# Two gather stages on GpSimd: an unrolled program becomes a loop with copied indices

## The chip, the cores and the metric

The kernel runs on one core of one Trainium2 chip. The metric is device time in microseconds (us), the median of several executions.

## What is computed

Two graph layers, each followed by a mixture of experts, over 6250 nodes of 256 features and 206,250 edges sorted by destination. The change touches the parts that go over the edges:

```python
# first graph layer (GCN)
h = x @ W.T
msgs = norm[:, None] * h[src]
out = jax.ops.segment_sum(msgs, dst, num_segments=n)
...
# second graph layer (GAT), 4 heads
e = jax.nn.leaky_relu(al_src[src] + al_dst[dst], NEG_SLOPE)
emax = jax.ops.segment_max(e, dst, num_segments=n)
ee = jnp.exp(e - emax[dst])
denom = jax.ops.segment_sum(ee, dst, num_segments=n)
alpha = ee / (denom[dst] + 1e-16)
msg = h[src] * alpha[:, :, None]
out = jax.ops.segment_sum(msg, dst, num_segments=n)
```

## The kernel before

The program is a row of phases, each a block in which the engines run side by side; a phase ends with a barrier. The setup phase cuts the edges into steps: a step holds 4 x 128 edges (T = 4 tiles of 128) that belong to one block of 128 destination nodes. There are STEPS4 = 452 steps, which are 113 trips of R = 4. For every step the tables `edges[0]` to `edges[3]` hold four columns each: the source node, the destination within the block, and two masks. `edges[0]`, the source, is int32 and the others are float; ScalarE (ACT) writes them all in setup. Both edge phases read the sources from `edges[0]`.

The GCN phase (`gcn_steps_phase`, L465 to L538) works a step like this. GpSimd (POOL) issues four indirect DMAs (L489). Each takes 128 rows of 1 KB from the table in DRAM, named by one column of `edges[0]`, into one of four row buffers, `rows[r]`. VectorE (DVE) makes four one-hot matrices (L502). TensorE (PE) multiplies them with the rows into PSUM (L527), and DVE adds the sum to the accumulator of its block (L510). POOL's program is written out for all 452 steps with constant addresses and thresholds. Before the first gather of a step it waits for `sums_ready`, which says that the product of four steps earlier has been computed, so that the buffer is free. That wait rides on the gather instruction itself. PE and DVE run loops of 113 trips. ACT has nothing to do in this phase.

The GAT phase (`gat_steps_phase`, L1033 to L1347) has the same gathers (L1102, rows of 1040 bytes) behind a wait for `slots_free`, which PE counts up after the sums of a step (L1315). The other engines do more: PE turns the scores of the next step (L1282, the first reader of the gathered rows) and its one-hots (L1290), spreads maxima to the edges (L1301, L1308), and sums (L1315) in halves between these; DVE has a chain of small operations; ACT copies and takes exponentials, with `begins` (L1240) the first of a step. PE sums step n while it works on step n + 1 and reads the rows of step n + 4 at the start of the step after next: between the release of a buffer and its next use lies about one step of PE. ACT, PE and DVE write out the first and the last trip and loop over the rest.

In the trace, register, branch and semaphore instructions stand under the name of an engine's sequencer (POOLq, DVEq); an index scatter of the same kind as the gathers, with a register move ahead of each, is issued 49 times in the route phase (L1624).

## Time and profile before

| | us |
|---|---|
| median of 3 runs | 8762.16 |
| the 3 runs | 8696.67, 8762.16, 8844.06 |
| the profiled execution | 8844.06, span 8842.3 |
| GCN step phase in it | 2280 |
| GAT step phase in it | 3826 |
| PE busy | 6784.3 (77%) |
| VectorE busy | 4331.3 (49%) |
| GpSimd busy | 3589.3 (41%) |
| ScalarE busy | 1278.1 (14%) |

Times are those of one profiled execution. "Busy" leaves out register, branch and semaphore instructions. A gather's busy time on GpSimd is not the time of the transfer: the views give the time from issue to landing by itself. The granted clock is a share of 2.4 GHz: 0.50 is 1.2 GHz.

### The profile page before, as it was taken

To read this page: it belongs to the slowest core of one execution; us is meant where nothing else is said; L and a number is where in the kernel's file an instruction comes from. 1 tells how busy PE (TensorE), PEld (TensorE's weight loads), DVE (VectorE), ACT (ScalarE), POOL (GpSimd) and SP (SyncE) were. 2 spreads that over 40 slices of the span, in tenths; PEclk is the share of its full clock that TensorE was granted. 3 is DMA by queue.
4 is the path that set the end of the run, shared out by engine and by line. 5 is a ranking of instruction groups with operands and counts; after the bars stand their busy time and mean duration, and the time that the engine had idled before them with its cause. 6 is when DMAs were issued, how large, how long until landed. Compare 5 with 4: busy or idle time off the path is not lost. (4 is left out here: it accounts for less than half of the span.)

```text
span 8842.3 us, 110804 instructions
## 1 busy us (share of the span) xinstructions
PE 6784.3 (77%) x27673; PEld 5300.0 (60%) x27673; DVE 4331.3 (49%) x16357; ACT 1278.1 (14%) x4334; POOL 3589.3 (41%) x3827
## 2 busy tenths in 40 slices
PE   3455555555556777769999999999999999972596
PEld 2334344343335666657777777777777777752364
DVE  8822222222223555554665555555555555556234
ACT  0000000000001333323111111111111111111121
POOL 0077777777772000002444444444444444420202
PEclk5677777777777888877655555555555555555798
DMA  2033333333331000003222222222222222220222
GB/s 81 24 104 105 104 105 105 105 105 105 105 105 55 0 0 0 0 8 96 69 66 63 62 63 62 63 63 63 63 62 63 62 63 62 63 67 4 78 74 87
DMA packets 264356, 581.12 MB, mean 66 GB/s; under 512 B 66160, under 2 KB 142768, under 8 KB 264164
## 3 DMA queue, kind: packets, MB, share of 16 engines
q0 software_dynamic: 178912, 491.51, 20.2%
q1 hardware_dynamic: 85380, 88.95, 3.1%
q8 instruction: 17, 0.28, 0.0%
q14 instruction: 47, 0.39, 0.0%
HBM read 532.43 MB, written 49.20 MB: 66 GB/s over the span
## 5 line engine op out<-in xcount | busy, mean ns | idle before, releaser
L1102 POOL DMA_INDIRECT gat_steps_rows<-table,edges x1808 | 1713.2, 948 | 2265.6 <-PE gat_steps_sum_ps L1315 1673.9
L489 POOL DMA_INDIRECT gcn_steps_rows<-table,edges x1808 | 1715.7, 949 | 983.3 <-issue 528.8
L527 PE MATMUL gcn_steps_sum_ps<-gcn_steps_rows,gcn_steps_onehot 128*128 128x256 f32 x3616 | 1321.4, 529 | 956.1 <-DVE gcn_steps_onehot L502 523.0
L1315 PE MATMUL gat_steps_sum_ps<-gat_steps_rows,gat_steps_onehot 128*128 128x260 f32 x3616 | 1852.1, 637 | 0.0
L527 PEld LDWEIGHTS gcn_steps_sum_ps<-gcn_steps_rows,gcn_steps_onehot 128*128 128x128 f32 x3616 | 902.1, 261 | 1375.1 <-DVE gcn_steps_onehot L502 711.5
L1315 PEld LDWEIGHTS gat_steps_sum_ps<-gat_steps_rows,gat_steps_onehot 128*128 128x128 f32 x3616 | 920.2, 295 | 91.2
L510 DVE TENSOR_TENSOR acc<-gcn_steps_sum_ps,acc 128x256 f32 x452 | 192.0, 425 | 1554.3 <-PE gcn_steps_sum_ps L527 1554.3
L1301 PEld LDWEIGHTS gat_steps_cand_ps<-gat_steps_cand,gat_steps_onehot 128*128 128x128 f32 x3616 | 752.7, 293 | 98.2 <-DVE gat_steps_cand L1143 56.0
L1308 PEld LDWEIGHTS gat_steps_edge_ps<-gat_steps_dst_max,gat_steps_onehot_t 128*128 128x128 f32 x3616 | 769.3, 313 | 0.2 <-DVE gat_steps_dst_max L1174 0.2
L1308 PE MATMUL gat_steps_edge_ps<-gat_steps_dst_max,gat_steps_onehot_t 128*128 128x8 f32 x3616 | 717.6, 327 | 0.0
L1301 PE MATMUL gat_steps_cand_ps<-gat_steps_cand,gat_steps_onehot 128*128 128x5 f32 x3616 | 688.0, 314 | 0.7 <-DVE gat_steps_cand L1143 0.7
L1204 DVE TENSOR_TENSOR gat_steps_rows<-gat_steps_rows,gat_steps_weight_ps 128x1024 f32<-128x1024 f32 x452 | 549.7, 1216 | 8.5 <-ACT gat_steps_rows L1259 2.7
L627 POOL TENSOR_TENSOR moe_rstd<-moe_ve,moe_minus_half 128x1 f32<-128x1 f32 x98 | 53.7, 548 | 1121.2 <-DVE moe_ve L644 1121.2
L1127 DVE TENSOR_SCALAR gat_steps_onehot<-iota,edges 128x128 f32<-128x128 f32 x1808 | 502.0, 281 | 1.9 <-PEq L845 1.9
L807 PE MATMUL moe_hid_ps<-moe_xn_t,moe_w 128*128 128x128 f32 x3136 | 499.0, 315 | 0.0
L807 PEld LDWEIGHTS moe_hid_ps<-moe_xn_t,moe_w 128*128 128x128 f32 x3136 | 472.0, 226 | 42.1 <-issue 31.9
L1290 PE MATMUL gat_steps_onehot_ps<-ident,gat_steps_onehot 128*128 128x128 f32 x1808 | 478.0, 419 | 1.5 <-DVE gat_steps_onehot L1127 1.5
L502 DVE TENSOR_SCALAR gcn_steps_onehot<-iota,edges 128x128 f32<-128x128 f32 x1808 | 412.9, 302 | 118.3 <-DVE acc L510 82.5
L1194 DVE TENSOR_TENSOR gat_steps_z<-gat_steps_edge_ps,gat_steps_rows 128x16 f32<-128x16 f32 x452 | 80.3, 178 | 776.2 <-PE gat_steps_edge_ps L1308 776.1
L1245 ACT COPY gat_steps_score_t<-gat_steps_turn_ps 16x128 f32<-16x128 f32 x452 | 115.6, 256 | 2125.5 <-PE gat_steps_turn_ps L1284 2125.5
L816 PE MATMUL moe_y_ps<-moe_w,moe_hid 128*128 128x256 f32 x1568 | 421.0, 397 | 0.0
L1290 PEld LDWEIGHTS gat_steps_onehot_ps<-ident,gat_steps_onehot 128*128 128x128 f32 x1808 | 373.6, 225 | 57.0 <-issue 31.0
(294 smaller groups left out, 7485.8 us busy)
## 6 DMA issues: line engine op xcount, KB each, us to landing
gcn_steps_rows<-table,edges POOLq DMA_INDIRECT x1808, 2.8
gat_steps_rows<-table,edges POOLq DMA_INDIRECT x1808, 2.8
expert_w<-in_L_ffn_w SPq DMA_DIRECT2D x16, 1024.0 KB, 9.7
sent<-setup_zeros SPq DMA_DIRECT2D x8, 1040.0 KB, 13.1
expert_xe<-sent SPq DMA_DIRECT2D x8, 1040.0 KB, 5.5
answers<-expert_y SPq DMA_DIRECT2D x64, 128.0 KB, 1.7
table<-gat_table_row SPq DMA_DIRECT2D x49, 130.0 KB, 2.0
x_all<-in_x SPq DMA_DIRECT2D x1, 6272.0 KB, 27.5
```

Of the source, the lines that this page charges most:

```text
L489: nc.gpsimd.indirect_dma_start(out=rows[r][:, t, :], out_offset=None, in_=g["table0"][:, :], in_offset=bass.IndirectOffsetOnAxis(ap=index[ ...
L502: ins = v.tensor_scalar(onehot[r % 2][:, t, :], g["iota"][:, :], g["edges"][1][:, bass.ds(j * (R * T) + (r * T + t), 1)], None, ALU.is_equal)
L527: ins = nc.tensor.matmul(sum_ps[r % 2][:, :], onehot[r % 2][:, t, :], rows[r][:, t, :], start=(t == 0), stop=(t == T - 1))
L807: ins = t.matmul(hid_ps[e % 2][:, f, :], w1[:, e, c, f * P:(f + 1) * P], xn_t[k][:, c, :], start=(c == 0), stop=(c == KC - 1))
L816: ins = t.matmul(y_ps[e % 2][:, :], hid[e % 2][:, f, :], w2[:, e, f, :], start=(f == 0), stop=(f == KC - 1))
L1102: nc.gpsimd.indirect_dma_start(out=rows[r][:, t, :], out_offset=None, in_=g["table1"][:, :], in_offset=bass.IndirectOffsetOnAxis(ap=index[ ...
L1127: ins = v.tensor_scalar(onehot[r][:, t, :], g["iota"][:, :], g["edges"][1][:, bass.ds(j * (R * T) + (r * T + t), 1)], None, ALU.is_equal)
L1204: v.tensor_tensor(msg, msg, w, ALU.mult).then_inc(rows_weighed, 1)
L1290: ins = t.transpose(onehot_ps[:, n, :], onehot[r][:, n, :], g["ident"][:, :])
L1301: ins = t.matmul(cand_ps[:, n, :], onehot[r][:, n, :], cand[:, n, :], start=True, stop=True)
L1308: ins = t.matmul(edge_ps[:, n, :], onehot_t[r % 2][:, n, :], dst_max[r % 2][:, :], start=True, stop=True)
L1315: ins = t.matmul(sum_ps[r % 2][:, :], onehot[r][:, n, :], rows[r][:, n, :], start=(n == 0), stop=(n == T - 1))
```

## The change

In both phases the unrolled program of POOL becomes a loop over the trips (`in_pairs`: two trips to a loop body, so that buffer numbers are constant). The gathers no longer read their column from `edges[0]` but from one of two small int32 tiles, `index0` and `index1`, which ACT fills with the 16 columns of a trip; `edges[0]` is float like the others. In the GCN phase POOL waits at the end of each trip until the rows of all its steps have landed and then releases the index tile (`index_used`). In the GAT phase ACT writes the next trip's tile after the weights of the trip's first step and needs no such release, and its loop is written out for pairs of trips. Before each step, POOL's wait for the free buffer is followed by an increment of a semaphore, `slots_taken`, that nobody reads.

```diff
--- before.py
+++ after.py
@@ -467,29 +467,52 @@
 
         R = 4
         TRIPS = STEPS4 // R
-        index = g["edges"][0]
+        index = [sb(f"index{k}", [P, R * T], I32) for k in range(2)]
         rows = [sb(f"rows{k}", [P, T, D]) for k in range(R)]
         onehot = [sb(f"onehot{k}", [P, T, P]) for k in range(2)]
         sum_ps = [ps(f"sum_ps{k}", D) for k in range(2)]
 
+        own = sem("own")
+        index_ready = sem("index_ready")
+        index_used = sem("index_used")
         rows_in = [sem(f"rows_in{k}") for k in range(R)]
         onehot_ready = sem("onehot_ready")
         sums_ready = sem("sums_ready")
         sums_added = sem("sums_added")
+        slots_taken = sem("slots_taken")
         block = ctx.enter_context(nc.Block())
+
+        @block.scalar
+        def _(act):
+            act.sem_inc(index_used, 2)
+
+            def indices(j, k):
+                act.wait_ge(index_used, j + 1)
+                nc.scalar.copy(index[k][:, :], tile_at(g["edges"][0], j, R * T)).then_inc(index_ready, 1)
+
+            in_pairs(act, TRIPS, indices)
 
         @block.gpsimd
         def _(pool):
             pool.sem_inc(sums_ready, R)
 
-            for n in range(STEPS4):
-                r = n % R
-                pool.wait_ge(sums_ready, n + 1)
-                for t in range(T):
-                    nc.gpsimd.indirect_dma_start(
-                        out=rows[r][:, t, :], out_offset=None, in_=g["table0"][:, :],
-                        in_offset=bass.IndirectOffsetOnAxis(ap=index[:, n * T + t:n * T + t + 1], axis=0)
-                        ).then_inc(rows_in[r], 16)
+            def gather(j, k):
+                pool.wait_ge(index_ready, j + 1)
+                for r in range(R):
+
+                    pool.wait_ge(sums_ready, j * R + (r + 1))
+                    pool.sem_inc(slots_taken, 1)
+                    for t in range(T):
+                        n = r * T + t
+                        ins = nc.gpsimd.indirect_dma_start(
+                            out=rows[r][:, t, :], out_offset=None, in_=g["table0"][:, :],
+                            in_offset=bass.IndirectOffsetOnAxis(ap=index[k][:, n:n + 1], axis=0)).then_inc(rows_in[r], 16)
+
+                for r in range(R):
+                    pool.wait_ge(rows_in[r], (j + 1) * (16 * T))
+                pool.sem_inc(index_used, 1)
+
+            in_pairs(pool, TRIPS, gather)
 
         @block.vector
         def _(dve):
@@ -1037,7 +1060,7 @@
         R = 4
         TRIPS = STEPS4 // R
         TH = T * H
-        index = g["edges"][0]
+        index = [sb(f"index{k}", [P, R * T], I32) for k in range(2)]
         rows = [sb(f"rows{k}", [P, T, RW]) for k in range(R)]
         onehot = [sb(f"onehot{k}", [P, T, P]) for k in range(R)]
         onehot_t = [sb(f"onehot_t{k}", [P, T, P]) for k in range(2)]
@@ -1065,6 +1088,8 @@
         sum_ps = [ps(f"sum_ps{k}", RW) for k in range(2)]
 
         own = sem("own")
+        index_ready = sem("index_ready")
+        slots_taken = sem("slots_taken")
         slots_free = sem("slots_free")
         rows_in = [sem(f"rows_in{k}") for k in range(R)]
         onehot_ready = sem("onehot_ready")
@@ -1095,14 +1120,19 @@
         def _(pool):
             pool.sem_inc(slots_free, R)
 
-            for n in range(STEPS4):
-                r = n % R
-                pool.wait_ge(slots_free, n + 1)
-                for t in range(T):
-                    nc.gpsimd.indirect_dma_start(
-                        out=rows[r][:, t, :], out_offset=None, in_=g["table1"][:, :],
-                        in_offset=bass.IndirectOffsetOnAxis(ap=index[:, n * T + t:n * T + t + 1], axis=0)
-                        ).then_inc(rows_in[r], 16)
+            def gather(j, k):
+                pool.wait_ge(index_ready, j + 1)
+                for r in range(R):
+
+                    pool.wait_ge(slots_free, j * R + (r + 1))
+                    pool.sem_inc(slots_taken, 1)
+                    for t in range(T):
+                        n = r * T + t
+                        nc.gpsimd.indirect_dma_start(
+                            out=rows[r][:, t, :], out_offset=None, in_=g["table1"][:, :],
+                            in_offset=bass.IndirectOffsetOnAxis(ap=index[k][:, n:n + 1], axis=0)).then_inc(rows_in[r], 16)
+
+            in_pairs(pool, TRIPS, gather)
 
         def run(eng, step):
 
@@ -1235,6 +1265,10 @@
         def _(act):
             s = nc.scalar
 
+            def indices(j, k):
+
+                s.copy(index[k][:, :], tile_at(g["edges"][0], j, R * T)).then_inc(index_ready, 1)
+
             def begins(j, r):
 
                 s.copy(begin[:, :, :], tile_at(g["edges"][2], j * R + r, T).unsqueeze(2).broadcast_to([P, T, H])
@@ -1259,18 +1293,33 @@
                 s.activation(headed(rows[r][:, :, :])[:, :, C:HW_].rearrange("p n one -> p (n one)"),
                              x.rearrange("p t h -> p (t h)"), ACT.Exp).then_inc(weights_ready, 1)
 
-            def step(j, r, first, last):
+            def step(j, r, k, last, ahead):
                 if not last:
                     begins(*after(j, r))
                     scores(*after(j, r))
                     onehots(*after(j, r))
                 fades(j, r)
                 weights(j, r)
-
+                if ahead and r == 0:
+
+                    indices(j + 1, 1 - k)
+
+            indices(0, 0)
             begins(0, 0)
             scores(0, 0)
             onehots(0, 0)
-            run(act, step)
+            for r in range(R):
+                step(0, r, 0, False, True)
+            assert TRIPS % 2 == 1
+            with act.Fori(0, (TRIPS - 3) // 2) as m:
+                for r in range(R):
+                    step(m * 2 + 1, r, 1, False, True)
+                for r in range(R):
+                    step(m * 2 + 2, r, 0, False, True)
+            for r in range(R):
+                step(TRIPS - 2, r, 1, False, True)
+            for r in range(R):
+                step(TRIPS - 1, r, 0, r == R - 1, False)
 
         @block.tensor
         def _(pe):
@@ -1868,7 +1917,7 @@
              "kept": sb("kept", [P, NB]), "slot": sb("slot", [P, NB])}
         g["xf"] = g["x"][:, :, :].rearrange("p b d -> p (b d)")
         with ExitStack() as graph:
-            g["edges"] = [sb(f"edges{n}", [P, SQ * P * T], F32 if n else I32, graph) for n in range(4)]
+            g["edges"] = [sb(f"edges{n}", [P, SQ * P * T], F32, graph) for n in range(4)]
             g["block_of_step"] = sb("block_of_step", [1, SQ * P], I32, graph)
             g["dinv"] = sb("dinv", [P, NB], F32, graph)
             g["state"] = sb("state", [P, NB * 2 * H], F32, graph)
```

## Rows read from the trace of the kernel before

**Rows 1.** By stretch: us, busy PE, PEld, DVE, ACT, POOL, granted clock, DMA, GB/s. GCN, GAT.

```profile
450.00:2730.00 2280.00, 1323.89 (x3632) 904.29 (x3631) 606.78 (x2264) 0.74 (x2) 1715.67 (x1808) 0.74 0.37 104
4071.00:7897.00 3826.00, 3746.57 (x14464) 3019.05 (x14464) 2248.96 (x10396) 630.33 (x2713) 1713.16 (x1808) 0.56 0.24 63
```

**Rows 2.** The GCN gathers' line, its releasers and landings.

```profile
L489 POOL DMA_INDIRECT gcn_steps_rows<-table,edges x1808: 940/946/1035, 456.9 to 2722.1; - x181
...
  issue: 528.8, 1736
...
  PE gcn_steps_sum_ps L527: 21.6, 71
...
DMA to landing us min/median/max: 2.6/2.8/4.9
```

**Rows 3.** Instructions in order of time: start, length, POOL, GCN.

```profile
1219.01 0.95 POOL L489 DMA_INDIRECT gcn_steps_rows<-table,edges  x1 [0.30 <-PE gcn_steps_sum_ps L527]
```

**Rows 4.** The same view for VectorE, GCN.

```profile
1203.91 0.42 DVE L510 TENSOR_TENSOR acc<-gcn_steps_sum_ps,acc 128x256 f32 x1 [3.92 <-PE gcn_steps_sum_ps L527]
1204.83 0.87 DVE L502 TENSOR_SCALAR gcn_steps_onehot<-iota,edges 128x128 f32<-128x128 f32 x4 [0.50 <-DVE acc L510]
1209.76 0.42 DVE L510 TENSOR_TENSOR acc<-gcn_steps_sum_ps,acc 128x256 f32 x1 [4.06 <-PE gcn_steps_sum_ps L527]
1210.42 0.89 DVE L502 TENSOR_SCALAR gcn_steps_onehot<-iota,edges 128x128 f32<-128x128 f32 x4 [0.23 <-DVE acc L510]
1215.30 0.42 DVE L510 TENSOR_TENSOR acc<-gcn_steps_sum_ps,acc 128x256 f32 x1 [3.98 <-PE gcn_steps_sum_ps L527]
...
1218.96 0.42 DVE L510 TENSOR_TENSOR acc<-gcn_steps_sum_ps,acc 128x256 f32 x1 [2.19 <-PE gcn_steps_sum_ps L527]
```

**Rows 5.** Busy time by stretch: one slow and one quick GAT step.

```profile
4562.51:4571.50 8.99, 8.99 (x34) 7.43 (x32) 4.94 (x24) 1.36 (x6) 3.78 (x4) 0.50 0.23 59
4571.50:4578.93 7.43, 6.93 (x35) 5.07 (x33) 5.30 (x26) 1.36 (x6) 3.96 (x5) 0.73 0.27 72
```

**Rows 6.** In order of time: POOL in GAT, first and last gathers of steps.

```profile
4563.42 0.95 POOL L1102 DMA_INDIRECT gat_steps_rows<-table,edges  x1 [4.18 <-PE gat_steps_sum_ps L1315]
...
4567.17 0.95 POOL L1102 DMA_INDIRECT gat_steps_rows<-table,edges  x1 [0.30 <-issue]
4572.41 0.94 POOL L1102 DMA_INDIRECT gat_steps_rows<-table,edges  x1 [4.30 <-PE gat_steps_sum_ps L1315]
...
4576.16 0.94 POOL L1102 DMA_INDIRECT gat_steps_rows<-table,edges  x1 [0.30 <-issue]
4578.75 1.18 POOL L1102 DMA_INDIRECT gat_steps_rows<-table,edges  x1 [1.65 <-PE gat_steps_sum_ps L1315]
...
4588.37 0.94 POOL L1102 DMA_INDIRECT gat_steps_rows<-table,edges  x1 [4.69 <-PE gat_steps_sum_ps L1315]
```

**Rows 7.** In order of time: PE in GAT; below, its weight loads.

```profile
4570.63 1.51 PE L1315 MATMUL gat_steps_sum_ps<-gat_steps_rows,gat_steps_onehot 128*128 128x260 f32 x3
...
4571.50 0.14 PEld L1282 LDWEIGHTS gat_steps_turn_ps<-ident,gat_steps_rows 128*16 128x16 f32 x1
...
4578.93 0.09 PEld L1282 LDWEIGHTS gat_steps_turn_ps<-ident,gat_steps_rows 128*16 128x16 f32 x1 [1.19 <-DMA gat_steps_rows<-table,edges]
```

**Rows 8.** Who waited for the GAT gathers.

```profile
  PEld gat_steps_turn_ps L1282: 161.0, 128
```

**Rows 9.** In order of time: ScalarE's copy of 128x16 in GAT.

```profile
4567.22 0.19 ACT L1240 COPY gat_steps_begin<-edges 128x16 f32 x1
```

**Rows 10.** The route phase's scatters and the moves between them.

```profile
L1624 POOLq MOVE  x49: 29/29/29, 8204.0 to 8251.0; - x49
L1624 POOL DMA_INDIRECT sent<-acc,route_index x49: 983/984/1022, 8204.8 to 8266.7; - x49
```

**Rows 11.** The source line of POOL's semaphore increment ahead of the GAT gathers.

```profile
L1096 POOLq EVENT_SEMAPHORE  x1: 17/17/17, 4070.8 to 4070.8; - x1
```

**Rows 12.** In order of time: the first GAT gather.

```profile
4071.58 1.05 POOL L1102 DMA_INDIRECT gat_steps_rows<-table,edges  x1 [173.64 <-SPq L1035]
```

## The prediction

> **What bounds the kernel now.** I read the stages first: busy time by stretch gives the GCN gather stage 2280 us and the GAT step stage 3826 us, together 69% of the span [rows 1]. In both, GpSimd (POOL) issues 1808 indirect gathers, four a step, 452 steps.
>
> In the GCN stage POOL is the bound. Its gathers take 0.949 us each, run from 456.9 to 2722.1, and the idle time before all but the first is 528.8 us of "issue" and 21.6 us after PE [rows 2]: 0.30 us each, even where PE is named as releaser [rows 3]. So one gather starts every 2265.2/1807 = 1.254 us, a step costs 5.01 us, a trip of four steps 20.06 us, and POOL never waits for anybody. The loop of PE and VectorE (DVE) is not far behind: DVE's additions follow each other after 5.85 and 5.54 us, and after 3.66 us where PE is fast [rows 4]. Over a whole trip at the slow pace that is about 4 x 5.6 = 22.4 us, which will matter below.
>
> In the GAT stage PE is the bound: busy 3746.6 of 3826 us at a mean granted clock of 0.56 [rows 1]. POOL waits there for `slots_free`. But the cover over the gather is thin. With PE at 1.2 GHz (0.50) a step takes 8.99 us; the step at full clock for part of its time (0.73) takes 7.43 us [rows 5]. In the slow steps the last gather of a step starts at 4567.17, lands 2.8 us later at 4569.97, and PE wants it at 4571.50: 1.5 us to spare. In the quick step the last gather starts at 4576.16, lands at 4578.96, and PE, 1.19 us idle, starts at 4578.93 [rows 6, 7]. That happens 128 times, 161.0 us of weight-load idle in all [rows 8].
>
> **The change, part by part.** (1) The indices: 16 columns a trip are copied to an int32 tile by ScalarE (ACT). The nearest row is ACT's copy of 128x16, 0.19 us [rows 9]; 113 copies a stage are 21 us. In the GCN stage ACT is empty and the copy is made one trip ahead. In the GAT stage it stands once a trip between the weights and `begins`; `begins` starts at 4567.22 [rows 9] and PE turns its result after 4571.50 [rows 7], over 4 us later, which hides the 0.2 us. I cost it at nothing; if the cover were gone, it would be 113 x 0.19 = 21 us. Writing the table of sources as float instead of integer in setup is the same number of copies: nothing.
>
> (2) GCN, inside a trip: before each step POOL waits for `sums_ready` in an instruction of its own, together with the increment of `slots_taken`. Does this break the 1.25 us rhythm? POOL's sequencer runs ahead: in the route stage 49 register moves stand between 49 scatters of the same kind, the last move at 8251.0 and the last scatter at 8266.7 [rows 10], 15.7 us or 12 scatters later. So such small instructions are done while earlier gathers run, and the semaphore they wait for (the product four steps back) is there. Cost nothing; if the cover is gone, see the third rival.
>
> (3) GCN, end of a trip: POOL now waits until all rows of the trip have landed before it frees the index tile and goes on. Nothing can be queued behind this wait; all later gathers stand behind it. Formerly the next gather started 1.25 us after the last one. Now: 2.8 us from issue to landing [rows 2], then a restart from an empty queue. For that I have one row: the increment on L1096 at 4070.8 is followed by the first gather at 4071.58, 0.8 us [rows 11, 12]. To this I add register work for the thresholds, 0.23 us as between DVE's addition and its one-hots, and the back edge, 0.50 - 0.23 = 0.27 us on DVE [rows 4]; it comes only every second trip here, and I leave it whole for the second semaphore instruction. Restart 1.30 us. Each trip is longer by 2.80 + 1.30 - 1.25 = 2.85 us; 112 trips have a successor: **319 us**. Bounds: restart 0.8 alone gives 2.35 x 112 = 263 us; register work and back edge doubled give 3.35 x 112 = 375 us. Zero or a gain is excluded, since POOL has no idle time in which the wait could hide. PE does not become the bound: POOL's trip will be 22.9 us, PE's slow one 22.4.
>
> The Trainium skill, "DMA: Bandwidth & Descriptors", section on the anatomy of one DMA by the software path, has a fit of about 2.0 us plus bytes/436e3, which for 131,072 bytes is an estimate of 2.3 us; by it the term would be 56 us smaller (9100 us in the end). The row says 2.8, and I go by the row.
>
> (4) GAT: the wait for `slots_free` moves from the gather itself to the instruction ahead of it. Now a gather that is already queued starts 0.27 us after PE's last matmul (4570.63 + 1.51 = 4572.14, start 4572.41 [rows 6, 7]). With the wait in the sequencer the gather is only prepared afterwards: 0.8 us from such an instruction [rows 11, 12] and some 0.06 to notice, 0.86 in place of 0.27. All four gathers of each step are 0.59 us later. In slow steps 1.5 us of slack swallow this. In the 128 places where PE waits already it is late at once: 128 x 0.59 = **76 us**. Bounds: 0, and 128 x 0.8 = 102. There is no wait for landings at the end of a trip in this stage.
>
> Sum: 319 + 76 = 395 us. The profiled execution took 8844 us (span 8842.3), which would give 9239; it was the slowest of the three shown, the median is 8762, so I predict 8762 + 395 = **9157 us**, 4.5% slower.
>
> **Rivals.** First, no delay in GAT: the sequencer sees `slots_free` early or the gather is as quick from a fresh start. For it: nothing in the rows; against it: the 0.8 us at L1096. 8762 + 319 = 9081 us.
>
> Second, GAT loses its quick steps. 452 steps of 8.99 us would be 4064 us, 238 more than the 3826 now. The quick steps depend on when PE gets the full clock, and this change lengthens the pause that follows. For it: the pause stands right behind the stretch at full clock; against it: the steps at the slow clock, from which a quick one arises, see no difference. 8762 + 319 + 238 = 9319 us.
>
> Third, the run-ahead is lost inside GCN trips: each first gather of a step starts 0.8 us after its predecessor's end, not 0.30. Against it are the moves of [rows 10]. 0.5 x 3 x 113 = 170 us more, 9327 us.
>
> Fourth, the back edge of the new loop stalls POOL's instruction stream. If a fetch took as long as a landing, 2.8 us, 56 back edges would add 157 us in GCN: 9314 us. DVE's back edge costs 0.27 us [rows 4]. The Trainium skill, "Runtime: NRT & Kernel Launch", Instruction fetch mechanics, warns that a taken branch out of the current window has to fetch its target, and speaks for unrolling; by the DVE row this does not happen in a body of that length.
>
> Fifth, the other side: not slower by 2%. Only the GAT stage can pay for this, by more full clock on PE. One quick stretch (4572.41 to 4588.37, 15.96 us for two steps) saves 2 x 8.99 - 15.96 = 2.0 us [rows 5, 6]. With the later gathers PE pauses longer, and if that brought it the full clock more often, 110 stretches beside the 128 would bring the kernel under +2%, 8937 us, and 198 would break even. I see no reason in the rows why they should come.
>
> **How the numbers follow.** Forecast 0.60; no delay in GAT 0.10; quick steps lost 0.09; run-ahead lost 0.08; fetch stall 0.04; more quick steps 0.06; others 0.03. The likeliest case's own range is 8762 + 263 + 0 = 9025 to 8762 + 375 + 102 = 9239. For 8 in 10 I take 9000 to 9360, which takes in all rivals on the slow side. About 2% is what a measurement of this kernel can tell from no change. Slower by over 2%: 0.91 (all but the fifth and part of the rest); within 2%: 0.07; faster: 0.02.
>
> **What the profile would show.** Right: the GCN stage some 2600 us long, gathers 1.25 us apart in groups of 16 with a gap of about 3.15 us (0.30 + 2.85) after each sixteenth, PE waiting for the DMA once a trip; in GAT the gather starting 0.86 us after PE instead of 0.27, the wait of L1282 up from 1.26 to some 1.85 us, slow steps still 8.99 us. The run-ahead rival would show as a longer gap before every fourth gather, the fetch rival as one in every 32. The forecast is wrong if GCN grows by under 260 us, or if the granted clock in GAT moves from 0.56 by more than 0.02.

## The result, and the profile after

| | before | after |
|---|---|---|
| median | 8729.4 us (4 runs, 8678 to 8844) | 9154.6 us (4 runs, 9152 to 9161) |
| profiled execution, span | 8842.3 us | 9151.0 us |
| GCN gathers, first to last start | 2265.2 us | 2601.8 us |
| GAT gathers, first to last start | 3804.1 us | 3776.3 us |

The changed kernel is slower by a ratio of 1.0501 (95% interval 1.0456 to 1.0547), 425 us between the medians. The forecast was 9157 us.

One plain fact is needed for all that follows: the kernel before scatters. Over all measurements of this study its 41 executions lie between 8506 and 8881 us, while all seven on record of the changed kernel, the four of the table among them, lie between 9132 and 9161. So the 309 us between the two profiled spans are not the loss; they are the loss less the fact that the first profile of the kernel before was one of its long executions. A second profile of it, used below, spans 8710.7 us. Ratios with an interval are taken over the faster executions of each kernel, so against this one they come out higher than its median would give.

The page of the changed kernel, costliest groups (line, engine, operation, tiles, count, busy us and mean ns, idle before and what ended most of it):

```profile
L1131 POOL DMA_INDIRECT gat_steps_rows<-table,gat_steps_index x1808 | 1717.2, 950 | 2234.1 <-PE gat_steps_sum_ps L1364 1612.6
...
L507 POOL DMA_INDIRECT gcn_steps_rows<-table,gcn_steps_index x1808 | 1719.2, 951 | 1318.2 <-ACT gcn_steps_index L491 689.9
```

POOL's idle time ahead of the GCN gathers (L507, formerly L489) is now ended for the most part by the copy of the indices, 689.9 us. This name misleads. 433 us of it is the single wait for the phase to begin, which was there before (it stands alone in the view of `late_release` below); the copy itself is a trip ahead. The source line's view splits it:

```profile
L507 POOL DMA_INDIRECT gcn_steps_rows<-table,gcn_steps_index x1808: 942/949/1039, 459.1 to 3060.9; - x181
...
  ACT gcn_steps_index L491: 689.9, 84
  issue: 619.4, 1695
...
  PE gcn_steps_sum_ps L550: 869.8, 236
...
DMA to landing us min/median/max: 2.6/2.7/4.7
```

PE now waits 869.8 us for the gathers against 433.1 us before (the same view of the kernel before). The same stage by stretch (us, busy PE, PEld, DVE, ACT, POOL, granted clock, DMA share, GB/s), answering to [rows 1]:

```profile
459.00:3067.00 2608.00, 1365.90 (x3614) 937.39 (x3615) 602.40 (x2255) 22.61 (x111) 1719.18 (x1808) 0.71 0.31 91
4411.00:8209.00 3798.00, 3577.58 (x14464) 2886.31 (x14464) 2244.03 (x10400) 636.51 (x2825) 1717.24 (x1808) 0.60 0.23 63
```

And the gathers themselves in order of time, two trip ends of GCN, answering to [rows 3]:

```profile
1214.46 0.95 POOL L507 DMA_INDIRECT gcn_steps_rows<-table,gcn_steps_index  x1 [0.30 <-issue]
1218.37 0.95 POOL L507 DMA_INDIRECT gcn_steps_rows<-table,gcn_steps_index  x1 [2.96 <-ACT gcn_steps_index L491]
1221.38 0.95 POOL L507 DMA_INDIRECT gcn_steps_rows<-table,gcn_steps_index  x1 [2.06 <-issue]
...
1238.98 0.94 POOL L507 DMA_INDIRECT gcn_steps_rows<-table,gcn_steps_index  x1 [0.30 <-issue]
1243.23 0.95 POOL L507 DMA_INDIRECT gcn_steps_rows<-table,gcn_steps_index  x1 [3.30 <-ACT gcn_steps_index L491]
```

From 1214.46, the last gather of a trip, to 1218.37, the first of the next, are 3.91 us; at the other trip end, which has the loop's back edge, 4.25 us; inside a trip 1.25 us as before. Over the phase the 112 trip ends hold 317 us more idle time than 112 ordinary gaps of 0.30 us, 2.83 us each. The 2.06 us at 1221.38 is something else and is taken up in the last section.

In GAT, the last matmul of PE's sums, POOL's next gather, and between them the increment that carries the wait, answering to [rows 6, 7] (three views):

```profile
5005.65 1.94 PE L1364 MATMUL gat_steps_sum_ps<-gat_steps_rows,gat_steps_onehot 128*128 128x260 f32 x4
```

```profile
5008.40 0.95 POOL L1131 DMA_INDIRECT gat_steps_rows<-table,gat_steps_index  x1 [1.65 <-PE gat_steps_sum_ps L1364]
```

```profile
L1128 POOLq EVENT_SEMAPHORE  x1: 17/17/17, 5007.6 to 5007.6; - x1
```

PE ends at 5005.65 + 1.94 = 5007.59, the gather starts at 5008.40: 0.81 us later, where it was 0.27. The increment comes within 0.1 us of PE's end, and nearly the whole 0.8 us lies between it and the gather. Who waited for the GAT gathers, answering to [rows 8], and PE's weight loads at the turn of the rows in order of time:

```profile
  PEld gat_steps_turn_ps L1331: 319.2, 175
```

```profile
5000.60 0.14 PEld L1331 LDWEIGHTS gat_steps_turn_ps<-ident,gat_steps_rows 128*16 128x16 f32 x1
...
5008.62 0.10 PEld L1331 LDWEIGHTS gat_steps_turn_ps<-ident,gat_steps_rows 128*16 128x16 f32 x1 [1.76 <-DMA gat_steps_rows<-table,gat_steps_index]
...
5017.15 0.14 PEld L1331 LDWEIGHTS gat_steps_turn_ps<-ident,gat_steps_rows 128*16 128x16 f32 x1
...
5025.15 0.10 PEld L1331 LDWEIGHTS gat_steps_turn_ps<-ident,gat_steps_rows 128*16 128x16 f32 x1 [1.71 <-DMA gat_steps_rows<-table,gat_steps_index]
...
5033.69 0.14 PEld L1331 LDWEIGHTS gat_steps_turn_ps<-ident,gat_steps_rows 128*16 128x16 f32 x1
...
5042.68 0.14 PEld L1331 LDWEIGHTS gat_steps_turn_ps<-ident,gat_steps_rows 128*16 128x16 f32 x1
```

A step in which PE has waited is 8.02 or 8.00 us long instead of 7.43; the one after it 8.53 us; one with neither (5033.69 to 5042.68) is 8.99 us, exactly as before. The mean wait is 319.2/175 = 1.82 us. This, and [rows 8], is idle time ahead of the weight load; the matmul behind it has idled less, 209.3 us in 167 places here and 71.0 us in 122 in the first profile of the kernel before. The mean granted clock of the phase is 0.60, where [rows 1] have 0.56.

### The profile page after: what moved, and what is told of

Read it like the earlier page. It is cut to its first block and busy times, and to the rows that moved or that the text cites. A ratio compares the mean times of both kernels' runs of the same rounds, so it can differ in the third digit from the quotient of the medians.

```text
span 9151.0 us, 114001 instructions
## 1 busy us (share of the span) xinstructions
PE 6665.2 (73%) x27673; PEld 5205.8 (57%) x27673; DVE 4322.7 (47%) x16357; ACT 1306.3 (14%) x4560; POOL 3597.3 (39%) x3827
## 5 line engine op out<-in xcount | busy, mean ns | idle before, releaser
L1131 POOL DMA_INDIRECT gat_steps_rows<-table,gat_steps_index x1808 | 1717.2, 950 | 2234.1 <-PE gat_steps_sum_ps L1364 1612.6
L550 PE MATMUL gcn_steps_sum_ps<-gcn_steps_rows,gcn_steps_onehot 128*128 128x256 f32 x3616 | 1367.3, 544 | 1246.4 <-DMA gcn_steps_rows<-table,gcn_steps_index 869.8
L507 POOL DMA_INDIRECT gcn_steps_rows<-table,gcn_steps_index x1808 | 1719.2, 951 | 1318.2 <-ACT gcn_steps_index L491 689.9
L550 PEld LDWEIGHTS gcn_steps_sum_ps<-gcn_steps_rows,gcn_steps_onehot 128*128 128x128 f32 x3616 | 938.0, 272 | 1675.3 <-DVE gcn_steps_onehot L525 779.5
L1364 PE MATMUL gat_steps_sum_ps<-gat_steps_rows,gat_steps_onehot 128*128 128x260 f32 x3616 | 1792.5, 619 | 0.0
L1364 PEld LDWEIGHTS gat_steps_sum_ps<-gat_steps_rows,gat_steps_onehot 128*128 128x128 f32 x3616 | 894.2, 287 | 92.3
L1350 PEld LDWEIGHTS gat_steps_cand_ps<-gat_steps_cand,gat_steps_onehot 128*128 128x128 f32 x3616 | 719.6, 282 | 94.1 <-DVE gat_steps_cand L1173 38.9
L1357 PEld LDWEIGHTS gat_steps_edge_ps<-gat_steps_dst_max,gat_steps_onehot_t 128*128 128x128 f32 x3616 | 710.5, 291 | 0.5 <-DVE gat_steps_dst_max L1204 0.5
L1357 PE MATMUL gat_steps_edge_ps<-gat_steps_dst_max,gat_steps_onehot_t 128*128 128x8 f32 x3616 | 663.1, 312 | 0.0
L1350 PE MATMUL gat_steps_cand_ps<-gat_steps_cand,gat_steps_onehot 128*128 128x5 f32 x3616 | 661.4, 307 | 0.7 <-DVE gat_steps_cand L1173 0.7
```

The lines of the kernel that those rows point to most:

```text
L507: ins = nc.gpsimd.indirect_dma_start(out=rows[r][:, t, :], out_offset=None, in_=g["table0"][:, :], in_offset=bass.IndirectOffsetOnAxis(ap= ...
L550: ins = nc.tensor.matmul(sum_ps[r % 2][:, :], onehot[r % 2][:, t, :], rows[r][:, t, :], start=(t == 0), stop=(t == T - 1))
L1131: nc.gpsimd.indirect_dma_start(out=rows[r][:, t, :], out_offset=None, in_=g["table1"][:, :], in_offset=bass.IndirectOffsetOnAxis(ap=index[ ...
L1350: ins = t.matmul(cand_ps[:, n, :], onehot[r][:, n, :], cand[:, n, :], start=True, stop=True)
L1357: ins = t.matmul(edge_ps[:, n, :], onehot_t[r % 2][:, n, :], dst_max[r % 2][:, :], start=True, stop=True)
L1364: ins = t.matmul(sum_ps[r % 2][:, :], onehot[r][:, n, :], rows[r][:, n, :], start=(n == 0), stop=(n == T - 1))
```

## The experiments

**One phase at a time.** `gcn_only` is the kernel before with the changed GCN phase alone, `gat_only` with the changed GAT phase alone; the table of sources stays int32 in both.

```diff
@@ gcn_only: gcn_steps_phase, with all that the change has there
-        index = g["edges"][0]
+        index = [sb(f"index{k}", [P, R * T], I32) for k in range(2)]
...
@@ gat_only: gat_steps_phase, with all that the change has there
-        index = g["edges"][0]
+        index = [sb(f"index{k}", [P, R * T], I32) for k in range(2)]
...
```

> Only the GCN phase is changed (loop, copied indices, landing wait); the GAT phase and the int32 table of setup stay. My theory: all 16 gathers of a trip stay 1.25 us apart and each trip end costs 2.8 us more, 112 x 2.83 = 317 us plus some 10 us for the start; so about 330 us over the kernel before, a ratio of 1.037 to 1.039. Rival (the GAT phase carries more than a quarter of the loss of 425 us): this kernel would be under +300 us.

> Only the GAT phase is changed. My theory: each first gather of a step starts 0.81 us after PE's sums and not 0.27, PE's mean wait at the turn of the gathered rows grows from 1.26 to about 1.8 us, and the kernel gets 76 to 95 us slower (ratio about 1.010). Rival one (the slack of the slow steps hides all and the difference of the medians is scatter of the kernel before): ratio 1.000 to 1.003. Rival two (PE gets more full clock with the longer waits, 0.60 in place of 0.56, and this pays for them): ratio 0.99 to 1.00.

`gcn_only` took 9027.6 us in the median of 4, with a wide scatter (8833 to 9133), 289 us over the 8738.6 us of the kernel before beside it; by the times alone that would fit the rival. Its GCN gathers decide: from 458.8 to 3054.8, 2596.0 us, 331 us more than before. Between the profiles of the kernels with the old GAT code it is this phase that scatters, as shown below. `gat_only` took 8805.5 us (8802 to 8817), 67 us over the median of the kernel before, a ratio of 1.0261 (1.0216 to 1.0306). The rows of its wait:

```profile
  PEld gat_steps_turn_ps L1308: 323.3, 176
```

These are the changed kernel's figures to within 5 us. Each phase changed alone takes what it takes in the changed kernel: the GCN gathers 2596.0 us (2601.8 there), the GAT gathers 3767.9 us (3776.3 there). So neither phase's loss needs the other. The medians, with the scatter in them, do not add up as neatly: 289 and 67 us, where the whole is 425.

**The landing wait alone.** The kernel before, unrolled, with one wait added at each trip end.

```diff
             for n in range(STEPS4):
                 r = n % R
+                if n and r == 0:
+                    for k in range(R):
+                        pool.wait_ge(rows_in[k], (n // R) * (16 * T))
+                    pool.sem_inc(landed, 1)
                 pool.wait_ge(sums_ready, n + 1)
```

> The kernel before, unrolled and with its own index table, but in the GCN phase POOL waits at each trip end until the rows of the trip have landed and then counts a semaphore up. My theory: this wait alone is the loss; the gap before every sixteenth gather is 2.8 us landing plus about 1.0 us restart less the gather's own 0.95, some 2.9 us in place of 0.30, 112 x 2.6 = 290 us, and the rest of the 317 is the register work of the loop. Rival (loop, back edge, index copies or instruction fetch cost a good part): under +200 us here.

Its gathers run from 457.6 to 3006.8, 2549.3 us: 284 us more than before, 272 of them in the trip-end gaps, 2.43 us each. (The kernel took 9008.9 us, 1.0458 with 1.0344 to 1.0571.) POOL in order of time at two trip ends:

```profile
1201.65 0.94 POOL L494 DMA_INDIRECT gcn_steps_rows<-table,edges  x1 [2.74 <-DMA gcn_steps_rows<-table,edges]
...
1225.90 0.94 POOL L494 DMA_INDIRECT gcn_steps_rows<-table,edges  x1 [2.72 <-DMA gcn_steps_rows<-table,edges]
```

The gap is 2.74 us with neither loop nor copies. In the changed kernel it is 2.96 and 3.30 us. So 284 of 337 us belong to the wait. By subtraction the loop's register work and back edge, which stand behind the wait and so on the path, add 0.22 us at one trip end and 0.57 at the other, 45 us. The last 7 us are gathers that are themselves a little longer (1719.2 us in sum against 1711.8).

**Half of the waits.** The same after every second trip only.

```diff
-                if n and r == 0:
+                if n and n % (2 * R) == 0:
```

> As gcn_landing_wait, but with the landing wait after every second trip only: 56 waits in place of 112. If each wait costs its own 2.5 us, the GCN gathers take 2265 + 56 x 2.5 = 2405 us (2549 with all waits). If part of the cost were made up by a queue that refills or by PE catching up, the half would cost less than half of 284 us.

```profile
L494 POOL DMA_INDIRECT gcn_steps_rows<-table,edges x1808: 940/946/1095, 458.0 to 2865.8; - x181
...
  DMA gcn_steps_rows<-table,edges: 150.2, 55
```

2865.8 - 458.0 = 2407.8 us, 143 us over the kernel before with 56 waits, half of 284. The cost is strictly per wait; nothing is made up in between.

**Releasing the index tile later.** The changed kernel, with the landings of trip j - 1 awaited in the middle of trip j. The tile comes back half a trip later and is still in time, since there are two.

```diff
-            def gather(j, k):
+            def gather(j, k, first=False):
                 pool.wait_ge(index_ready, j + 1)
                 for r in range(R):
+                    if r == 2 and not first:
+                        for b in range(R):
+                            pool.wait_ge(rows_in[b], j * (16 * T))
+                        pool.sem_inc(index_used, 1)
                     pool.wait_ge(sums_ready, j * R + (r + 1))
...
-                for r in range(R):
-                    pool.wait_ge(rows_in[r], (j + 1) * (16 * T))
-                pool.sem_inc(index_used, 1)
-            in_pairs(pool, TRIPS, gather)
+            gather(0, 0, True)
+            assert TRIPS % 2 == 1
+            with pool.Fori(0, TRIPS // 2) as m:
+                gather(m * 2 + 1, 1)
+                gather(m * 2 + 2, 0)
```

> The changed kernel, but in the GCN phase POOL waits for the landings of trip j-1 in the middle of trip j (before its third step) and releases the index tile there; loop, copied indices and everything in GAT stay. My theory: the wait is then for something that has long landed, the gap before the sixteenth gather falls back to 0.30 us, the GCN gathers take 2266 us and the kernel is only the 76 to 95 us of the GAT phase above the one before (about 330 us faster than the changed kernel). Rival (the loop costs by itself: back edge, register work, instruction fetch): gaps of over 0.30 us stay at trip ends and the GCN gathers take over 2320 us.

```profile
L511 POOL DMA_INDIRECT gcn_steps_rows<-table,gcn_steps_index x1808: 942/946/1033, 457.5 to 2724.6; - x181
...
  issue: 495.7, 1627
  ACT gcn_steps_index L491: 433.4, 1
  DMA gcn_steps_rows<-table,gcn_steps_index: 34.1, 112
```

112 gaps end with the landing, 34.1 us in all: 0.30 us each, the ordinary gap. The gathers take 2724.6 - 457.5 = 2267.1 us, the kernel 8808.7 us (8805 to 8826), 346 us less than the changed kernel. The loop, its branches and its copied indices cost nothing as soon as the sequencer is ahead of the engine; in GCN they had a price only behind the landing wait.

**The place of the wait in GAT.** The kernel before, unrolled; the wait stands on an increment of its own.

```diff
                 pool.wait_ge(slots_free, n + 1)
+                pool.sem_inc(slots_taken, 1)
                 for t in range(T):
```

> The kernel before, unrolled, but in the GAT phase the wait for slots_free stands on an increment of its own ahead of the four gathers. My theory: the same 0.54 us later start as in the changed kernel, and the same cost, 76 to 95 us. Rival (the loop or the copied indices delay GAT, not the place of the wait): no change, 0.27 us after PE as before.

```profile
L1104 POOL DMA_INDIRECT gat_steps_rows<-table,edges x1808: 940/946/1205, 4072.0 to 7838.6; - x181
...
  PEld gat_steps_turn_ps L1284: 318.7, 176
```

8812.8 us (8801 to 8832; 1.0269 with 1.0222 to 1.0316), against 8805.5 of `gat_only`: one line does all that the changed GAT phase does. Its gathers start 0.81 us after PE and take 3766.6 us. No run has the loop with the wait riding on the gathers, so the loop is not shown here without its separate wait.

**The kernel before once more.** No edit.

> The kernel before, unchanged, profiled once more. The GAT phase of the same code has taken 3804, 3712, 3702 and 3549 us in four profiles (before, gcn_only, gcn_landing_wait, gcn_half_waits), while GCN was as expected in each. If this scatter belongs to the kernel before itself, GCN is 2266 us here too and all that differs from the first profile is the GAT phase and its mean clock. If it came from the edits in GCN, GAT is 3800 us again.

```profile
4072.00:7768.00 3696.00, 3595.78 (x14464) 2879.74 (x14464) 2249.12 (x10401) 631.13 (x2714) 1716.19 (x1808) 0.59 0.24 65
```

```profile
L1102 POOL DMA_INDIRECT gat_steps_rows<-table,edges x1808: 940/946/1181, 4072.8 to 7747.1; - x181
...
  PEld gat_steps_turn_ps L1282: 196.8, 173
```

Here the GAT gathers take 3674.3 us with 173 waits, where the first profile had 3804.1 us and 128. The mean clock is 0.59 against 0.56. The scatter belongs to the kernel before. Against this profile the GAT phase of `gat_wait_apart` is 92 us longer and that of the changed kernel 102 us. 173 x 0.54 = 93 us comes to the same sum, but the steps show that it is not the account.

PE's weight loads at the turn of the rows, from the same profile:

```profile
5439.85 0.14 PEld L1282 LDWEIGHTS gat_steps_turn_ps<-ident,gat_steps_rows 128*16 128x16 f32 x1
...
5447.30 0.10 PEld L1282 LDWEIGHTS gat_steps_turn_ps<-ident,gat_steps_rows 128*16 128x16 f32 x1 [1.00 <-DMA gat_steps_rows<-table,edges]
...
5453.94 0.10 PEld L1282 LDWEIGHTS gat_steps_turn_ps<-ident,gat_steps_rows 128*16 128x16 f32 x1 [0.78 <-DMA gat_steps_rows<-table,edges]
...
5460.77 0.10 PEld L1282 LDWEIGHTS gat_steps_turn_ps<-ident,gat_steps_rows 128*16 128x16 f32 x1 [1.03 <-DMA gat_steps_rows<-table,edges]
```

The step of 7.45 us is followed by two of 6.64 and 6.83 us: quick steps come in a series. The table counts the steps from one such weight load to the next, by whether the load at either end had waited (idle time over 0.2 us). The rest of the 451 steps begin behind a wait and end without one. The times are those of the GAT gathers, first to last start.

| profile | GAT gathers, us | in a series (waits at both ends) | a wait at the end only | no wait at either end |
|---|---|---|---|---|
| kernel before, first | 3804.1 | 16 | 111 | 213 |
| `gcn_only` | 3712.3 | 58 | 105 | 183 |
| `gcn_landing_wait` | 3701.6 | 66 | 99 | 187 |
| `before_look` | 3674.3 | 72 | 100 | 179 |
| `gcn_half_waits` | 3549.1 | 122 | 89 | 150 |
| changed kernel | 3776.3 | 7 | 166 | 112 |
| `gat_only` | 3767.9 | 13 | 162 | 114 |
| `late_release` | 3766.2 | 10 | 164 | 113 |
| `gat_wait_apart` | 3766.6 | 10 | 165 | 111 |

The first five have the old GAT code. A step in a series is on average 6.5 to 6.6 us long in them, one with no wait at either end 9.00 us, and the more steps stand in a series, the shorter is the phase. The last four have the later gathers: the series are almost gone, single waits are more frequent, and steps with no wait are fewer. So the later gather does more than lengthen the waits that were there, and what it costs depends on the execution of the kernel before beside it. `gat_wait_apart` takes 78 us more than the mean of the five, 38 us less than the longest and 218 us more than the shortest.

**A larger dose.** Five increments in place of one.

```diff
-                pool.sem_inc(slots_taken, 1)
+                for _ in range(5):
+                    pool.sem_inc(slots_taken, 1)
```

> As gat_wait_apart, but with five increments ahead of the gathers of a GAT step in place of one: a start 4 x 0.078 = 0.31 us later still, 1.13 us after PE's sums. The slow steps have 1.5 us of slack in the kernel before, 0.86 us would be used up. If the price of the late start is the number of places where PE waits times the delay, as gat_wait_apart suggests (176 x 0.54 = 95 us, measured 92 against the second profile of the kernel before), the GAT gathers take 3767 + 176 x 0.31 = 3821 us and the kernel some 55 us more than gat_wait_apart. Rival (the price comes from the pattern of PE's clock, which jumps): no proportion, a phase shorter than 3790 or longer than 3850 us.

```profile
L1105 POOL DMA_INDIRECT gat_steps_rows<-table,edges x1808: 940/946/1093, 4073.3 to 7896.8; - x181
...
  PEld gat_steps_turn_ps L1285: 434.5, 198
```

7896.8 - 4073.3 = 3823.5 us, 57 us over `gat_wait_apart` where 55 were expected; the kernel 8866.3 us, 53 us more (a ratio of 1.0395 to the kernel before, 1.0343 to 1.0448). The start is now 1.13 us after PE, the waits are 198. The forecast sum comes out, and the dose has its effect. Here too the steps shift besides: 196 have a wait at the end only (165 in `gat_wait_apart`), 58 have none at either end (111 there).

**Past the slack.** The same with `range(21)`.

> As gat_wait_apart, but with 21 increments in place of one ahead of the gathers, which delays them by a further 20 x 0.078 = 1.56 us. My theory is a floor for each GAT step: PE's sums end 0.64 us after it could turn the next rows, then 0.27 us, three gathers of 1.25 us, landing 2.8 us: 7.46 us before, 8.00 us with the wait apart, 9.56 us here. That is over the 8.99 us of a slow step, so every step takes 9.56 us whatever the clock, the phase 452 x 9.56 = 4321 us against 3766, and the kernel about 550 us more than gat_wait_apart. Rival (only the steps that waited before are hit): 200 x 1.56 = 310 us more.

9144.5 us (9137 to 9150), 332 us over `gat_wait_apart` and not 550. The phase takes 4090 us. PE's weight loads at the turn of the rows, in order of time:

```profile
5004.96 0.10 PEld L1285 LDWEIGHTS gat_steps_turn_ps<-ident,gat_steps_rows 128*16 128x16 f32 x1 [0.96 <-DMA gat_steps_rows<-table,edges]
...
5013.66 0.10 PEld L1285 LDWEIGHTS gat_steps_turn_ps<-ident,gat_steps_rows 128*16 128x16 f32 x1 [2.91 <-DMA gat_steps_rows<-table,edges]
...
5022.19 0.14 PEld L1285 LDWEIGHTS gat_steps_turn_ps<-ident,gat_steps_rows 128*16 128x16 f32 x1
...
5031.77 0.10 PEld L1285 LDWEIGHTS gat_steps_turn_ps<-ident,gat_steps_rows 128*16 128x16 f32 x1 [3.19 <-DMA gat_steps_rows<-table,edges]
```

The theory of a floor for every step falls. The step from 5022.19 to 5031.77 has 9.58 us, the floor as computed (9.56); but before it stands one of 8.53 us without any wait. Of 451 steps 157 end without a wait. The pattern most often seen is of three steps: one of 8.53 us without a wait, one of about 9.6 and one of about 9.0 us with one. A reason that fits is that where PE has waited, its sums, and with them the release of the buffer, were done before the wait, so that the next gather has this much of a start; no run tests it by itself. The rival (only the places that waited, 310 us) is near, though for another reason: 298 weight loads wait here, in steps that did not wait before.

**Taking the wait out of GAT.** The kernel before, with each tile of a row buffer released by its own matmul (L1315) and awaited by its own gather.

```diff
-            pool.sem_inc(slots_free, R)
+            pool.sem_inc(slots_free, R * T)
...
-                pool.wait_ge(slots_free, n + 1)
                 for t in range(T):
+                    pool.wait_ge(slots_free, n * T + (t + 1))
...
-                if T - 1 in tiles:
-                    ins.then_inc(slots_free, 1)
+                    ins.then_inc(slots_free, 1)
...
-                    dve.wait_ge(slots_free, n - 2 + R)
+                    dve.wait_ge(slots_free, (n - 2 + R) * T)
```

> The kernel before, but in GAT each gather waits for its own tile of the row buffer, released by the matmul that reads this tile, not for all four. The first two gathers can start in the middle of PE's step. By the theory of a floor it falls by 2.5 us, from 7.46 to about 5 us; PE never waits for rows any more, quick steps take 6 to 6.5 us in place of 7.46, and the phase gets at least 130 x 1 = 130 us shorter. Rival (PE's clock alone sets the phase and the wait in quick steps is made up elsewhere): no change over the scatter of the kernel before.

```profile
L1102 POOL DMA_INDIRECT gat_steps_rows<-table,edges x1808: 940/945/1051, 4074.6 to 7509.9; - x181
...
  PEld gat_steps_turn_ps L1282: 12.2, 2
```

```profile
5009.34 0.14 PEld L1282 LDWEIGHTS gat_steps_turn_ps<-ident,gat_steps_rows 128*16 128x16 f32 x1
...
5018.34 0.14 PEld L1282 LDWEIGHTS gat_steps_turn_ps<-ident,gat_steps_rows 128*16 128x16 f32 x1
...
5024.52 0.10 PEld L1282 LDWEIGHTS gat_steps_turn_ps<-ident,gat_steps_rows 128*16 128x16 f32 x1
```

Two waits are left, at the start of the phase. The quick step from 5018.34 to 5024.52 has 6.18 us where it had 7.43; slow steps stay at 8.99 or 9.00. The gathers take 3435.3 us, 239 less than in the second profile of the kernel before, and 114 less than in the shortest of the five with the old GAT code. The kernel takes 8482.3 us (8470 to 8499), 3.0% under the median beside it (8748.1), a ratio of 0.9894 (0.9826 to 0.9962). All its six executions lie below the fastest of the kernel before, and they lie within 30 us. So it is faster, but against the faster executions of the kernel before by 1.1% only.

**Both repairs in the changed kernel.** `late_release` with the release by tile in GAT, each tile's wait on an increment of its own.

```diff
-                    pool.wait_ge(slots_free, j * R + (r + 1))
-                    pool.sem_inc(slots_taken, 1)
                     for t in range(T):
                         n = r * T + t
+                        pool.wait_ge(slots_free, j * (R * T) + (n + 1))
+                        pool.sem_inc(slots_taken, 1)
...
```

> The changed kernel with its loops and copied indices, with the late release of the index tile in GCN (late_release) and with the release tile by tile in GAT (gat_tile_release), each tile's wait again on an increment of its own. If the loss of the change lies in these two waits alone, both phases are as in the unrolled kernel with release by tile: GCN 2267 us, GAT 3430 to 3460 us, about 8490 us in all and 3% under the median of the kernel before. If the loop with its waits apart has a price where the gathers are released one by one (0.81 us after PE for each), PE's waits at the turn of the rows come back and the kernel is over 8600 us.

```profile
L1135 POOL DMA_INDIRECT gat_steps_rows<-table,gat_steps_index x1808: 940/945/1145, 4073.7 to 7469.6; - x181
...
  PEld gat_steps_turn_ps L1335: 12.7, 2
```

8434.1 us (8422 to 8440): 7.9% under the changed kernel, 3.2% under the median of the kernel before beside it (8711.2), a ratio of 0.9824 (0.9713 to 0.9935). It beats both kernels, the kernel before in every execution. Why the GAT gathers take 3395.9 us here and 3435.3 in `gat_tile_release`, although each starts 0.81 and not 0.27 us after its matmul, stays open.

## Why the prediction held, and where it did not

*GCN, the end of a trip: 2.85 us, 319 us in all.* The trip ends measured 2.83 us and 317 us; the phase grew by 337. The rest is nine pauses of 1.76 us (16 us) and gathers 3.5 us longer in sum. The parts were less well placed than their sum: the landing wait with its bare restart is 2.43 us (2.35 was the lower bound), the register work and the back edge together 0.40 us where the term had 0.50. The separate experiments show the cause: the wait alone brings it, half of the waits bring half, and moved to where the rows have long landed it is gone.

*Inside a trip, and the copies: nothing.* Right; the gap stays 0.30 us, and `late_release` shows 2267 us with every copy, wait and branch in place.

*GAT, the delay: 0.59 us for each place in which PE waits.* It is 0.54: the trace has the increment 0.04 us after PE's end, where the term took 0.06 from no row, and the gather 0.78 us behind the increment, where it had 0.8. The mean wait rose from 1.26 to 1.82 us (1.85 was named), and `gat_wait_apart` shows that the place of the wait alone brings it. The step that failed is the next one, "In the 128 places where PE waits already it is late at once: 128 x 0.59 = 76 us", together with its ground that steps at the slow clock see no difference. The number 128 was that of one execution. The kernel before has 173 such places in its second profile, the changed kernel 175, at a clock of 0.60 and not 0.56. So the prediction's own test on the clock ("by more than 0.02") went against it. Nor are they the same places: the later gather all but ends the series of quick steps and makes single waits more frequent, so that steps at the slow clock do see a difference. The term measures 92 to 102 us against the second profile, -28 us against the first, which is no loss at all, and 227 us against the shortest GAT phase with the old code. That 76 us came near to the first of these was luck.

*The base.* To set the sum against the median of 8762 and not against the profiled 8844 was worth 82 us and decided how close the forecast came. The base was 33 us above the median of 8729 that was measured beside the changed kernel, and the sum of 395 us was 30 us short of the 425. Both errors cancel: that the forecast missed by 2 us is luck, while a loss of about this size is not. Later medians of the kernel before were between 8553 and 8748 us; a forecast in absolute microseconds to within some tens can hold here only because the changed kernel does not share that scatter.

*The rivals.* No delay in GAT: excluded by the 0.81 us. Lost quick steps: seen in part. The steps in a series, the quickest, fell from 16 in the first and 72 in the second profile of the kernel before to 7; but places with a wait are no fewer than in these two, and steps with no wait at either end fell from 213 and 179 to 112, so the phase is far from the 4064 us of that rival. Lost run-ahead: excluded by the gap of 0.30 us inside a trip. A fetch stall at the back edge: a trip end with the back edge is 0.33 us longer than one without, no more. The Trainium skill, "Runtime: NRT & Kernel Launch", Instruction fetch mechanics, warns of taken branches whose target lies outside the stretch of program that is held. This loop of two trips, 32 gathers and some 30 small instructions, shows no such stall; whether so short a body leaves that stretch at all, no run shows. More full clock: the clock did rise against the first profile, but `gat_wait_apart` and the second profile of the kernel before put it at 0.60 and 0.59, and the five profiles with the old GAT code lie between 0.56 and 0.62. So no gain of clock by the change is shown.

The estimate after the Trainium skill's fit ("DMA: Bandwidth & Descriptors", anatomy of one DMA) would have given 2.3 us for a landing; the view says 2.7 us in the changed kernel, and the 317 us bear the row out.

## What to carry to other kernels

Behind a wait for a transfer on the queue that issues the transfers stood a full landing plus a restart, 2.43 us more each time; awaited half a round later, with two buffers, the same release cost nothing. A wait that rides on a prepared gather let it start 0.54 us earlier than one on an instruction ahead of it, and this mattered where the consumer had no slack. Release a buffer in the pieces in which it is read: that was worth 114 to 369 us of the GAT phase, by the profile of the old code beside it, and it ended PE's waits but for two. And before subtracting two profiles, profile the kernel before twice.

## What was unexpected

The kernel before scatters by 4% and none of the variants that change the arrival of the GAT rows does: `gat_only`, `gat_wait_apart`, `late_release`, both kernels with the release by tile and the changed kernel itself stay within 15 to 31 us. In four profiles with the old GAT code besides the first, the gathers of that phase took 3549, 3674, 3702 and 3712 us at clocks of 0.62, 0.59, 0.58 and 0.58. The step counts above say what differs, the number of steps in a series of quick ones. What starts and ends a series, and so sets the share of full clock in one execution, and why a gather 0.54 us later keeps the series from forming, stays open.

After a restart, the second gather once in every 208 gathers starts 2.06 us after the first has ended and not 0.30 (1221.38 above; nine times in the phase, about 300 us apart). It is the same in the unrolled kernel with landing waits, comes four times with half of the waits and never where the queue does not run empty. Its cause was not looked for; it is not the loop.
